# A fused adaLN, state-space and mixture-of-experts layer: token-major state output, up products of the first group moved ahead, two low parts on VectorE, and one LayerNorm moved into the beginning

## The chip, the cores and the metric

The kernel runs on one core of one Trainium2 chip. The metric is device time in microseconds; three runs of the kernel before gave a median of 459.62 us (459.34 to 459.88). Lower is better. The engines are called PE (TensorE), DVE (VectorE), ACT (ScalarE), POOL (GpSimd) and SP (SyncE, which here only issues DMAs).

## The reference: what is computed

The input is x of 16 batches of 256 tokens by 128 channels. A small matrix gives six modulation vectors for each batch (shift, scale and gate of two halves). The first half is a LayerNorm, a state-space step with 64 states (a running product and a running sum along the tokens) and a projection back; the second is a LayerNorm and a mixture of 64 experts of width 64, of which every token takes its best 8, beside a shared expert.

```
h = layernorm(x) * (1 + ca) + sa
dA = exp(A * softplus(h @ Wd + bd));  dB = (dA - 1) / (A + 1e-6) * (h @ WB + bB)
Ct = exclusive cumprod(dA);  s = cumsum(dB / (Ct + 1e-6))
Y = (Ct * Ct * s) @ Wo.T + bo
x = x + ga * Y
h = layernorm(x) * (1 + cb) + sb
routed = sum over the 8 chosen experts of w_e * (silu(h @ W_up[e]) @ W_down[e])
x = x + gb * (silu(h @ Ws_up) @ Ws_down + routed)
```

Here ga and gb are gates with at least 0.25 of size, w_e the normalised sigmoids of the chosen affinities.

## The kernel before

**Tiles and groups.** Two batches make a group of GT = 512 tokens in TL = 4 tiles of 128; there are G = 8 groups. Two experts fill 128 partitions, so each group has 33 chunks: chunk 0 is the shared expert, chunks 1 to 32 (NR = 32) are pairs of experts. All weights stay in SBUF as a high and a low part (fp32r), and each product is made of three matmuls: low weights by high activations, high by high, high weights by low activations.

**A chunk's way.** `up` writes the hidden values of a chunk into one of RING = 4 PSUM banks (PE, lines 1576, 1577, 1580). ACT applies SiLU (`silu_part`, L533). DVE multiplies by the routing weights of the chunk's experts, spread over the partitions (`weigh`, L993), into an SBUF ring `g_ring`. ACT rounds that to the high part (`hi_part`, L545), POOL subtracts to get the low part (`lo_part`, L422), and PE accumulates the three `down` matmuls (L1590, L1591, L1593) into `down_ps`. PE runs `up` six chunks ahead of `down`.

**Turns.** Everything is written out by hand. `turn(g)` runs the chunks of group g at steps j = 3 to 35 on each engine, and at fixed steps (the tables `PE_NEXT`, `ACT_NEXT`, `DVE_NEXT`, `..._AHEAD`) it does pieces of the next group's second half and of the first half of the group after that. `turn(0)` and `turn(6)` are written out, turns 1 to 5 are one hardware loop, and the last group's chunks are written out behind it. Engines wait on semaphores only.

**The state output before.** At step 4 `state_out` multiplies the projection (stationary, 64 rows by 128) with the state `y_sb` (moving, 64 rows by 256 tokens) for both batches, which gives channels on partitions. ACT multiplies by the gate and adds the gated bias (`gate1`, L452) into `uT`, PE turns that back with four transposes (`residual1`, L1438), and DVE adds it to x (L880).

**The beginning.** Until about 55 us the first group goes alone through all of its steps. DVE's chain of small operations sets the pace: it runs group 0's state and router and, between them, group 1's state. PE fills its waits with transposes of the identity (`keep_busy`, `pulse`, L1530), each `pulse` waiting for a point (`beat`) in DVE's chain. The routing weights `cw` of the first four chunks are spread by PE (`spread_first`, L1551); those from chunk 5 on go out to DRAM (`cw_d`) and come back as `cw_b` by broadcasting DMAs on SP's queue, 512 KB for two chunks.

**The end.** After the last chunk of group 7, ACT scales, PE transposes, DVE adds and two DMAs store the output.

## Time and profile before

| what | value |
|---|---|
| median of three runs | 459.62 us (459.34 to 459.88) |
| the profiled execution: its own time | 458.6 us |
| its span, first to last instruction | 456.8 us |
| busy in the span: PE, DVE, ACT, POOL | 442.0, 378.2, 370.5, 361.6 us |
| instructions | 9416 |
| mean granted TensorE clock | 0.987 of full |
| DMA | 76.5 MB, mean 167 GB/s |

Some 1.8 us of the execution lie outside the span. "Busy" of PE counts a pipelined matmul from its start to its modelled end, so that neighbouring matmuls overlap; the pace of PE is read from the distance between their starts.

### The profile page before, as it was taken

How to read it: one execution, taken by the hardware profiler on the slowest of the kernel's cores; microseconds unless marked ns; L12 is line 12 of the kernel's file. 1: busy time of each engine (PE TensorE's matmuls, PEld its weight loads, DVE VectorE, ACT ScalarE, POOL GpSimd, SP SyncE). 2: the span in 40 equal slices, each digit the busy share in tenths (PEclk: the TensorE clock that was granted, in tenths of full speed). 3: DMA queues.
4: the chain of work that ended last, by engine and by line, in shares of the span. 5: the costliest groups of instructions: out<-in, count | busy, mean ns of one | idle time of the engine just before them, and what ended most of it. 6: DMA issues, size and time to landing. Idle time of an engine off the chain costs nothing.

```text
span 456.8 us, 9416 instructions
## 1 busy us (share of the span) xinstructions
PE 442.0 (97%) x2141; PEld 355.0 (78%) x2141; DVE 378.2 (83%) x1142; ACT 370.5 (81%) x742; POOL 361.6 (79%) x293
## 2 busy tenths in 40 slices
PE   8958899999999999999999999999999999999996
PEld 7747678877887878877887878877887878878884
DVE  6879878999889997999889988999889976845551
ACT  2735389878998889878988889878988889888884
POOL 2675187888878897888878797988879798879995
PEclk8898999999999999999999999999999999999999
DMA  7890397549753787549662976459662986379840
GB/s 176 189 249 3 79 213 195 149 123 243 186 168 88 206 199 208 142 111 242 190 176 65 235 195 190 138 136 240 164 184 64 246 234 179 98 196 242 222 112 23
DMA packets 45417, 76.50 MB, mean 167 GB/s; under 512 B 14528, under 2 KB 29136, under 8 KB 45392
## 3 DMA queue, kind: packets, MB, share of 16 engines
q1 hardware_dynamic: 42448, 75.42, 64.0%
q10 hardware_dynamic: 2944, 0.80, 0.8%
q8 instruction: 9, 0.15, 0.2%
q14 instruction: 16, 0.13, 0.1%
HBM read 73.05 MB, written 3.15 MB: 167 GB/s over the span
## 4 chain that ended last, share of the span: by engine, by line
PE 89%; DVE 6%; issue 1%; ACT 1%; DMA 1%; POOL 1%; POOLq 0%; DVEq 0%; ACTq 0%; SPq 0%
PE down_ps L1590 13%; PE down_ps L1593 13%; PE down_ps L1591 13%; PE up_ps L1576 12%; PE up_ps L1580 12%; PE up_ps L1577 12%; PE T_ps L1438 2%; PE Q_ps L1516 1%; PE up_ps L1530 1%; PE T_ps L1463 1%; PE Q_ps L1499 1%; PE Q_ps L1438 1%; DMA x_sb<-in_L_attn_x 1%; POOL g_lo L422 1%; PE T_ps L1564 1%
## 5 line engine op out<-in xcount | busy, mean ns | idle before, releaser
L422 POOL TENSOR_TENSOR g_lo<-g_ring,g_hi 128x512 fp32r<-128x512 f32 x256 | 329.2, 1312 | 64.5 <-ACT g_hi L545 62.1
L993 DVE TENSOR_TENSOR g_ring<-up_ps,cw_b 128x512 f32<-128x512 f32 x252 | 166.1, 683 | 45.6 <-ACT up_ps L533 26.5
L545 ACT CAST g_hi<-g_ring 128x512 fp32r<-128x512 f32 x256 | 156.9, 614 | 15.6 <-PE down_ps L1593 11.4
L533 ACT ACTIVATE up_ps<-up_ps 128x512 f32<-128x512 f32 x252 | 147.6, 586 | 2.8 <-PE up_ps L1580 1.3
L1590 PE MATMUL down_ps<-g_hi,down_lo 128*128 128x512 f32 x256 | 106.2, 415 | 0.0
L1593 PE MATMUL down_ps<-g_lo,down_hi 128*128 128x512 f32 x256 | 101.5, 396 | 0.4 <-POOL g_lo L422 0.3
L1591 PE MATMUL down_ps<-g_hi,down_hi 128*128 128x512 f32 x256 | 101.0, 394 | 0.0
L1576 PE MATMUL up_ps<-h_hi,up_lo 128*128 128x512 f32 x249 | 98.4, 395 | 0.8 <-DVE g_ring L989 0.8
L1580 PE MATMUL up_ps<-h_lo,up_hi 128*128 128x512 f32 x249 | 98.2, 395 | 0.0
L1577 PE MATMUL up_ps<-h_hi,up_hi 128*128 128x512 f32 x249 | 98.1, 394 | 0.0
L1593 PEld LDWEIGHTS down_ps<-g_lo,down_hi 128*128 128x128 f32 x256 | 48.1, 188 | 12.6 <-POOL g_lo L422 1.3
L1590 PEld LDWEIGHTS down_ps<-g_hi,down_lo 128*128 128x128 f32 x256 | 48.3, 188 | 11.0 <-issue 2.0
L1576 PEld LDWEIGHTS up_ps<-h_hi,up_lo 128*128 128x128 f32 x249 | 46.9, 188 | 12.4 <-issue 1.6
L1577 PEld LDWEIGHTS up_ps<-h_hi,up_hi 128*128 128x128 f32 x249 | 46.9, 188 | 11.0
L1580 PEld LDWEIGHTS up_ps<-h_lo,up_hi 128*128 128x128 f32 x249 | 46.8, 188 | 10.9
L1591 PEld LDWEIGHTS down_ps<-g_hi,down_hi 128*128 128x128 f32 x256 | 48.4, 189 | 8.7
L1530 PE MATMUL up_ps<-ident 128*128 128x128 f32 x117 | 20.3, 325 | 5.7 <-DVE p_sb L1296 1.6
L1530 PEld LDWEIGHTS up_ps<-ident 128*128 128x128 f32 x117 | 16.3, 168 | 8.4 <-DVE p_sb L1296 1.8
L405 POOL TENSOR_TENSOR down_lo<-stage,down_hi 128x1024 fp32r<-128x1024 f32 x4 | 9.4, 2366 | 8.3 <-ACT down_hi L600 5.3
L531 ACT ACTIVATE T_ps<-T_ps 128x512 f32<-128x512 f32 x8 | 4.7, 583 | 9.6 <-PE T_ps L1571 9.6
L489 ACT ACTIVATE xn<-x_sb,ln 128x128 f32 (+1 forms) x28 | 11.5, 483 | 0.8 <-DVE ln L774 0.5
L393 POOL TENSOR_TENSOR up_lo<-stage,up_hi 128x1024 fp32r<-128x1024 f32 x4 | 9.4, 2367 | 2.9 <-ACT up_hi L607 2.9
(297 smaller groups left out, 514.0 us busy)
## 6 DMA issues: line engine op xcount, KB each, us to landing
cw_b<-cw_d SPq DMA_DIRECT2D x252, 256.0 KB, 4.2
stage<-in_L_ffn_W_down SPq DMA_DIRECT2D x4, 512.0 KB, 7.1
x_sb<-in_L_attn_x SPq DMA_DIRECT2D x7, 256.0 KB, 4.5
out<-out_sb SPq DMA_DIRECT2D x7, 256.0 KB, 4.2
stage<-in_L_ffn_W_up SPq DMA_DIRECT2D x6, 256.0 KB, 4.8
cw_d<-cw_T SPq DMA_DIRECT2D x16, 64.0 KB, 2.1
stage<-in_L_ffn_W_up ACTq DMA_DIRECT2D x2, 256.0 KB, 5.1
wmod_sb<-in_L_wmod SPq DMA_DIRECT2D x1, 384.0 KB, 3.4
```

The source lines that it names most:

```text
L422: nc.gpsimd.tensor_tensor(g_lo[:, half_slot(ch)], g_ring[:, place_of(ch)], g_hi[:, half_slot(ch)].bitcast(fp32), ALU.subtract).then_inc(lo ...
L533: nc.scalar.activation(up_ps[slot(ch)][:], up_ps[slot(ch)][:], ACT.Silu).then_inc(s_done, 1)
L545: nc.scalar.copy(g_hi[:, half_slot(ch)], g_ring[:, place_of(ch)]).then_inc(hi_done, 1)
L993: nc.vector.tensor_tensor(g_ring[:, place_of(ch)], up_ps[slot(ch)][:], cw_b[:, q % SLOTS, place * GT:(place + 1) * GT], ALU.mult).then_inc ...
L1438: last = nc.tensor.transpose(dst[:, t * P:(t + 1) * P], src(t), ident[:])
L1530: nc.tensor.transpose(bank[:, 0:P], ident[:], ident[:])
L1576: nc.tensor.matmul(u[:], up_lo[:, ch, :], h2_hi[:], start=True, stop=False)
L1577: middle = nc.tensor.matmul(u[:], up_hi[:, ch, :], h2_hi[:], start=False, stop=False)
L1580: nc.tensor.matmul(u[:], up_hi[:, ch, :], h2_lo[:], start=False, stop=True).then_inc(up_done, 1)
L1590: nc.tensor.matmul(down_ps[:], down_lo[:, ch - 1, :], g_hi[:, half_slot(ch)], start=False, stop=False)
L1591: nc.tensor.matmul(down_ps[:], down_hi[:, ch - 1, :], g_hi[:, half_slot(ch)], start=False, stop=False)
L1593: nc.tensor.matmul(down_ps[:], down_hi[:, ch - 1, :], g_lo[:, half_slot(ch)], start=False, stop=ch == NC - 1).then_inc(down_done, 1)
```

## The change

**Token-major state output.** Each of the eight groups gets its own copy of the projection, already multiplied by the group's gates: POOL multiplies once (`Wo_scaled`, kept in two slots of `g_ring` that are not used yet), PE transposes eight times (`turn_Wo`), ACT copies. `state_out` then takes blocks of 128 tokens of `y_sb` as the stationary operand and moves the projection through, so that tokens lie on partitions. The transposes, `gate1` and `uT` are gone. The gated bias is spread over the partitions once (`spread_bo`, 16 small matmuls; four ACT copies into `bo_rows`), and POOL adds it to x for each group after LayerNorm 1 has read x (`add_bias`, at step 17 of a turn). DVE adds the state output to x in two halves. In the loop ACT copies the group's projection to `Wo_now` (`output_weights`, step 13).

**Beginning.** x of group 2 is loaded earlier, and its LayerNorm 1 moments and deviations are computed on DVE in the beginning, the deviations interleaved with those of group 0's LayerNorm 2; `turn(0)` leaves them out. The up products of chunks 4 to 7 run while DVE is in the router, that of chunk 8 between the spreads. ACT puts SiLU of chunks 1 to 7 into `g_ring`, so `weigh` of chunks 5 to 7 reads both operands from SBUF. The transposes for `cw_d` go ahead of the first spread, the two stores of `cw_d` go out on two queues, and the first pair of `cw_b` comes in four DMAs with a semaphore for each chunk.

**End.** The low parts of the last two chunks are made on DVE.

```diff
     FIRST = 2
+    EARLY_UP = 7
     TURN = 3
+    ENDING = 2
...
+        Wo_T = sb("Wo_T", [P, G, D])
+        Wo_now = sb("Wo_now", [P, D])
+        bo_rows = sb("bo_rows", [P, BATCH, D])
...
             sync.dma_start(WB_sb[:], WB).then_inc(WB_in, 16)
+            sync.dma_start(x_sb[:, 2], x_v[2]).then_inc(x_in[2], 16)
...
+                    nc.gpsimd.tensor_tensor(
+                        Wo_scaled, Wo_sb[:].unsqueeze(1).broadcast_to([P, G, 2, N]),
...
+            def add_bias(g):
+
+                pool.wait_ge(xn1_done, TL * (g + 1))
+                pool.wait_ge(bo_done, 1 if isinstance(g, int) and g < 2 else 4)
...
+                nc.gpsimd.tensor_tensor(x_sb[:, g].rearrange("p (h u) d -> p h u d", h=2),
...
+                                        ALU.add).then_inc(bias_done, 1)
...
+            add_bias(0)
             for k in range(2):
                 split_down(k)
...
+                    if not last and j == POOL_BIAS:
+                        add_bias(g + 2)
...
             split(3)
+            rates(1, down_ps)
             split_down(0)
-            rates(1, down_ps)
-            act.wait_ge(gates_done, 1)
-            act.wait_ge(y_ps, 1)
-            modulate_first(uT, Q_ps, GA, BOGA, u_done)
             split_down(1)
+            for n, (k, bank) in enumerate(((3, up_ps[3]), (1, Q_ps), (2, T_ps))):
+                act.wait_ge(bo_ps, n + 2)
+                nc.scalar.copy(bo_rows[:, 4 * k:4 * k + 4].rearrange("p b d -> p (b d)"), bank[:]).then_inc(bo_done, 1)
...
             def residual1(g):
-                dve.wait_ge(u_ps, g + 1)
-                mark(nc.vector.tensor_tensor(x_sb[:, g].rearrange("p t d -> p (t d)"),
-                                             x_sb[:, g].rearrange("p t d -> p (t d)"), Q_ps[:], ALU.add))
+                dve.wait_ge(y_ps, g + 1)
+                dve.wait_ge(bias_done, g + 1)
+                for half in (1, 0):
+                    tiles = slice(half * TL // 2, (half + 1) * TL // 2)
...
             first_step_size()
+            dve.wait_ge(x_in[2], 16)
+            moments1_a(2)
             decay_and_next_step_size()
-            dve.wait_ge(gates_done, 1)
-            dve.wait_ge(y_ps, 1)
-            modulate_first(uT, T_ps, GA, BOGA, u_half)
+            dve.wait_ge(y_done, 1)
             decay_a(1, down_ps)
+            residual1(0)
             decay_rest(1)
-            residual1(0)
             moments2_a(0)
...
             moments2_b(0)
+            moments1_b(2)
...
+            for ch in range(NC - ENDING, NC):
+                last_lo_part(G - 1, ch)
             finish_last(G - 1)
...
             def norm1(g, bank=T_ps):
+                pe.wait_ge(sum_read, 2 * g)
...
-                for half in range(2):
-                    rows = slice(half * N, (half + 1) * N)
-                    last = nc.tensor.matmul((Q_ps, T_ps)[half][:, half * S:(half + 1) * S], Wo_T[rows, :], y_sb[rows, :],
-                                            start=True, stop=True)
+                if not isinstance(g, int):
+                    pe.wait_ge(wo_done, g - 1)
+                for u in range(TL // 2):
+                    for half in range(2):
+                        rows = slice(half * N, (half + 1) * N)
+                        weights = Wo_T[rows, g, :] if isinstance(g, int) else Wo_now[rows, :]
+                        last = nc.tensor.matmul((Q_ps, T_ps)[half][:, (half * TL // 2 + u) * P:(half * TL // 2 + u + 1) * P],
+                                                y_sb[rows, u * P:(u + 1) * P], weights, start=True, stop=True)
                 last.then_inc(y_ps, 1)
...
+            def turn_Wo(bank, g0, g1):
+
+                for g in range(g0, g1):
+                    last = nc.tensor.transpose(bank[:, (g - g0) * D:(g - g0 + 1) * D],
+                                               Wo_scaled[:, g].rearrange("d h n -> d (h n)"), ident[:])
+                return last
+
+            def spread_bo(k, bank):
+
+                for b in range(4):
+                    last = nc.tensor.matmul(bank[:, b * D:(b + 1) * D], mod[:, BOGA, 4 * k + b:4 * k + b + 1].broadcast_to([D, P]),
+                                            ident[:], start=True, stop=True)
+                last.then_inc(bo_ps, 1)
...
             pe.wait_ge(cw_done, 1)
+            pe.wait_ge(s_done, chunks(0, RING))
+            route(0, up_ps[3])
             spread_first(1, Q_ps)
-            route(0, up_ps[3])
...
             pe.wait_ge(dw_lo, NP)
             pe.wait_ge(rate_read, 1)
-            pe.wait_ge(g_done, 4)
             for j in range(TURN):
-                up(0, j + UP)
                 down(0, j)
```

PE, before, from the router's end to the first turn (`cw` is the routing weights, `gsh` and `dsh` the shared expert's operands). The third product of each `up` writes with the line 1580:

```order
L1530 MATMUL Q_ps<-ident 128x128 x28
L1551 MATMUL Q_ps<-ident,cw 64x128 x8
L1523 MATMUL up_ps<-ident,cw 128x128 x2
L1551 MATMUL T_ps<-ident,cw 64x128 x8
L1551 MATMUL Q_ps<-ident,cw 64x128 x8
...
L1580 MATMUL up_ps<-h_lo,up_hi 128x512
L1551 MATMUL T_ps<-ident,cw 64x128 x8
...
L1580 MATMUL up_ps<-h_lo,up_hi 128x512
L1586 MATMUL down_ps<-gsh_hi,dsh_lo 128x512
```

The same place on PE in the changed kernel, where the `up` rows of chunks 4 to 7 stand ahead of the eight fillers:

```order
L1670 MATMUL up_ps<-h_lo,up_hi 128x512
L1616 MATMUL Q_ps<-ident 128x128 x8
L1595 MATMUL up_ps<-ident,cw 128x128 x2
L1637 MATMUL Q_ps<-ident,cw 64x128 x8
L1637 MATMUL T_ps<-ident,cw 64x128 x8
L1637 MATMUL Q_ps<-ident,cw 64x128 x8
...
L1670 MATMUL up_ps<-h_lo,up_hi 128x512
L1637 MATMUL T_ps<-ident,cw 64x128 x8
L1676 MATMUL down_ps<-gsh_hi,dsh_lo 128x512
```

Seven `up` products now stand ahead of the router's end instead of three, and of the five that stood between the router's end and the third `down` only chunk 8's is left.

PE around the state output of a turn, before:

```order
L1580 MATMUL up_ps<-h_lo,up_hi 128x512
L1499 MATMUL Q_ps<-y_sb,Wo_T 128x256
L1499 MATMUL T_ps<-y_sb,Wo_T 128x256
L1590 MATMUL down_ps<-g_hi,down_lo 128x512
...
L1580 MATMUL up_ps<-h_lo,up_hi 128x512
L1438 MATMUL Q_ps<-ident,uT 128x128 x4
```

And in the changed kernel:

```order
L1670 MATMUL up_ps<-h_lo,up_hi 128x512
L1574 MATMUL Q_ps<-Wo_T,y_sb 128x128
L1574 MATMUL T_ps<-Wo_T,y_sb 128x128
L1574 MATMUL Q_ps<-Wo_T,y_sb 128x128
L1574 MATMUL T_ps<-Wo_T,y_sb 128x128
L1680 MATMUL down_ps<-g_hi,down_lo 128x512
```

Two products of 256 columns became four of 128, and the four transposes of `uT` one step later are gone.

DVE in the beginning, from the state of group 0 to the moments of its second LayerNorm, before:

```order
L1241 TENSOR_TENSOR y_sb<-V_ps,Ct 128x256
L735 TENSOR_SCALAR uT<-T_ps,mod 128x256
L811 TENSOR_SCALAR V_ps<-down_ps,A 128x256
L812 TENSOR_SCALAR n_sb<-V_ps 128x256
L816 SCALAR_TENSOR_TENSOR V_ps<-n_sb,V_ps 128x256
L880 TENSOR_TENSOR x_sb<-x_sb,Q_ps 128x512
```

And in the changed kernel:

```order
L1306 TENSOR_TENSOR y_sb<-V_ps,Ct 128x256
L862 TENSOR_SCALAR V_ps<-down_ps,A 128x256
L863 TENSOR_SCALAR n_sb<-V_ps 128x256
L934 TENSOR_TENSOR x_sb<-x_sb,T_ps 128x256
L934 TENSOR_TENSOR x_sb<-x_sb,Q_ps 128x256
L867 SCALAR_TENSOR_TENSOR V_ps<-n_sb,V_ps 128x256
```

The gating on DVE is gone, the addition to x is split, and one operation of group 1's decay has moved behind it.

## Rows read from the trace of the kernel before

**Rows 1.** The page: busy time of the engines, and the costliest group on POOL.
```profile
PE 442.0 (97%) x2141; PEld 355.0 (78%) x2141; DVE 378.2 (83%) x1142; ACT 370.5 (81%) x742; POOL 361.6 (79%) x293
...
L422 POOL TENSOR_TENSOR g_lo<-g_ring,g_hi 128x512 fp32r<-128x512 f32 x256 | 329.2, 1312 | 64.5 <-ACT g_hi L545 62.1
```

**Rows 2.** Windows: busy us (x instructions) per engine, PE clock, DMA share, GB/s.
```profile
36.00:39.00 3.00, 2.92 (x15) 2.48 (x14) 2.57 (x10) 1.64 (x4) 1.87 (x1) 0.54 0.00 0
111.00:162.00 51.00, 51.00 (x241) 41.10 (x240) 46.01 (x138) 44.55 (x92) 42.42 (x35) 1.00 0.63 169
```

**Rows 3.** Timeline of PE, steps 4 and 5 of turn 1: start us, us.
```profile
111.80 0.40 PE L1580 MATMUL up_ps<-h_lo,up_hi 128*128 128x512 f32 x1
112.13 0.48 PE L1499 MATMUL Q_ps<-y_sb,Wo_T 64*128 64x256 f32 x1
...
113.10 0.39 PE L1591 MATMUL down_ps<-g_hi,down_hi 128*128 128x512 f32 x1
...
114.03 0.39 PE L1580 MATMUL up_ps<-h_lo,up_hi 128*128 128x512 f32 x1
114.26 0.60 PE L1438 MATMUL Q_ps<-ident,uT 128*128 128x128 f32 x4
...
114.93 0.39 PE L1591 MATMUL down_ps<-g_hi,down_hi 128*128 128x512 f32 x1
```

**Rows 4.** Timeline of the beginning, 16 to 34 us: group 0's state to its LayerNorm 2.
```profile
16.05 0.49 DVE L1169 TENSOR_SCALAR V_ps<-Q_ps,A 128x256 f32<-128x256 f32 x1 [1.41 <-PE Q_ps L1489]
...
27.05 0.42 DVE L1241 TENSOR_TENSOR y_sb<-V_ps,Ct 128x256 f32<-128x256 f32 x1
...
29.24 0.53 ACT L482 ACTIVATE down_ps<-down_ps,bBr,rA 128x256 f32<-128x256 f32 x1
...
31.20 0.68 DVE L880 TENSOR_TENSOR x_sb<-x_sb,Q_ps 128x512 f32<-128x512 f32 x1
...
31.93 0.29 DVE L887 BATCH_NORM_STATS2 stats<-x_sb 128x6 f32<-128x128 f32 x1
...
33.25 0.29 DVE L894 BATCH_NORM_AGGREGATE V_ps<-stats 128x2 f32<-128x6 f32 x3
```

**Rows 5.** Timeline, 36 to 56 us: the router to the first turn.
```profile
36.44 0.60 DVE L730 TENSOR_SCALAR xn<-x_sb,ln 128x128 f32<-128x128 f32 x2
...
47.33 0.60 DVE L968 TENSOR_TENSOR cw<-ez,V_ps 128x256 f32<-128x256 f32 x1
...
47.98 1.09 PE L1551 MATMUL Q_ps<-ident,cw 128*64 128x128 f32 x16 [0.40 <-DVE cw L968]
...
49.12 0.69 DVE L989 TENSOR_TENSOR g_ring<-g_ring,Q_ps 128x512 f32<-128x512 f32 x1 [0.47 <-PE Q_ps L1551]
...
52.37 0.96 DVE L857 RECIPROCAL V_ps<-V_ps 128x128 f32<-128x128 f32 x1
52.63 7.38 SPq L326 DMA_DIRECT2D cw_b<-cw_d  x10
...
54.98 0.47 PE L1576 MATMUL up_ps<-h_hi,up_lo 128*128 128x512 f32 x1 [0.81 <-DVE g_ring L989]
```

**Rows 6.** Timeline of DVE, 56 to 62 us: the first chunks weighed with `cw_b`.
```profile
57.58 1.29 DVE L993 TENSOR_TENSOR g_ring<-up_ps,cw_b 128x512 f32<-128x512 f32 x2 [0.87 <-DMA cw_b<-cw_d]
59.82 1.29 DVE L993 TENSOR_TENSOR g_ring<-up_ps,cw_b 128x512 f32<-128x512 f32 x2 [0.95 <-DMA cw_b<-cw_d]
```

**Rows 7.** DVE and POOL in timelines near 261 us; then a group of all turns.
```profile
261.51 1.09 DVE L866 TENSOR_TENSOR_SCAN s_sum<-dB,zeros 128x256 f32<-128x256 f32 x1
...
259.50 2.56 POOL L422 TENSOR_TENSOR g_lo<-g_ring,g_hi 128x512 fp32r<-128x512 f32 x2 [1.14 <-ACT g_hi L545]
...
L844 DVE TENSOR_TENSOR_SCAN Ct<-dA,zeros 128x255 f32<-128x255 f32 x7 | 4.8, 683 | 0.0
```

**Rows 8.** Timeline of PE at the end: the last down products.
```profile
450.40 0.40 PE L1591 MATMUL down_ps<-g_hi,down_hi 128*128 128x512 f32 x1
...
452.17 0.50 PE L1593 MATMUL down_ps<-g_lo,down_hi 128*128 128x512 f32 x1 [0.27 <-POOL g_lo L422]
```

More of the change, by code:

```diff
@@ L324, in spread_weights @@
                 rows = cw_d[bass.ds(g, 1)].rearrange("o (h c) t -> (o h) (c t)", h=2)
+                if isinstance(g, int) and g == 0 and q == FIRST:
+                    for place in range(PAIR):
+                        for h in range(2):
+                            sync.dma_start(cw_b[h * F:(h + 1) * F, q % SLOTS, place * GT:(place + 1) * GT],
+                                           rows[h:h + 1, (q * PAIR + place) * GT:(q * PAIR + place + 1) * GT].broadcast_to(
+                                               [F, GT])).then_inc((first_in, cw_in[q % SLOTS])[place], 16)
+                    return
                 for h in range(2):
@@ L662, in turn @@
                     step(g, j)
-                    if j == following["gate1"]:
-                        gate1(g + 1)
+                    if not last and j == ahead["output_weights"]:
+                        output_weights(g + 2)
                     if j == following["normalise2"]:
@@ L682, in turn @@
                         finish(g)
-            for j in range(TURN):
-                step(0, j)
             turn(0)
@@ L1340, in _ @@
                 weigh(0, ch)
-            for k in range(2, G):
+            for k in range(3, G):
                 dve.wait_ge(x_in[k], 16)
@@ L1573, in up @@
             def up(g, ch):
[L1574 removed]
+                if isinstance(g, int) and g == 0 and ch - RING <= EARLY_UP:
+                    if ch > RING:
+                        pe.wait_ge(s_done, chunks(0, ch - RING))
+                else:
+                    need(pe, g_done, routed(g, ch - RING))
                 u = up_ps[slot(ch)]
```

154 lines of the change are left out of this document (100 added, 54 removed).

## The prediction, written before the changed kernel ran

> **What bounds the kernel now.** I read the page's busy times first: PE is busy for 442.0 of 456.8 us, the other three for 362 to 378 [rows 1]. The windows then separate the stages. In a window of one turn PE is busy for all 51 us at the full clock, while DVE has 5, ACT 6 and POOL 9 us free [rows 2]. The timeline of PE in that turn shows plain steps: from the product at 113.10 to that at 114.03 are four products, so one costs (114.03 - 113.10) / 4 = 0.2325 us [rows 3]. From the first turn on, time is what PE has in its queue. The beginning is different: there DVE's chain of small operations sets the pace, and PE reaches its first steady `up` at 54.98 us, after waiting for a product of DVE [rows 5]. The end has one wait of PE for POOL's low part [rows 8]. So I price three stages: the beginning by its chain, a turn by PE's rows, the end by its last wait.
>
> **The beginning, first half: group 0's state to its second LayerNorm.** Before, `y_sb` ends at 27.47 (27.05 + 0.42), the addition to x starts at 31.20, and the moments start at 31.93 [rows 4]. Between them lie the state output, its gating on two engines, and the transposes. In the changed kernel DVE goes from `y_sb` into `decay_a`, whose input from ACT (`rates`, at 29.24 before [rows 4]) is now ahead of the weight pieces and is done by about 27.1. So `decay_a` runs at 27.5 to 28.5, and the state output, started at 27.6 with about 1.0 us of passes (priced below), is ready at about 28.8. Two halves of the addition and the moved decay operation take about 0.75 and 0.45, which puts the moments at about 30.05: 31.93 - 30.05 = 1.9 us gained. Group 2's aggregates are new on this chain; four such take about 0.4 us (three in 0.29 [rows 4]). Its deviations lie in the gaps of group 0's dependent chain, and its four `bn_stats` lie in the 1.41 us for which DVE waits at 16.05 [rows 4]; were that cover gone, they would cost about 0.9. Left are 1.5 us at `xn` (before at 36.44 [rows 5]). ACT has four copies and a weight piece to do before its half of `xn`; by my count it is ready at about 34.9, when the deviations are too, so I put nothing down for it, at most 1 us. The PE clock was at 0.54 between 36 and 39 us [rows 2], its lower level for most of that stretch; PE now has some 20 more small matmuls ahead of it. If the clock stays up, transposes and affinities win back about 0.3. I take **1.7 us** earlier at the end of the router: `cw` ends at 47.93 before [rows 5] and at about 46.2 then.
>
> **The beginning, second half.** After `cw` the transposes of `route` go first (0.4), then the first spread (about 1.1 [rows 5]). The first `weigh` thus comes 1.65 after `cw` instead of 1.2 (49.12 - 47.93 [rows 5]): shift 1.3. From there to the end of the first reciprocal of group 1's state DVE needs what it needed before, 53.3 - 49.1 = 4.2 (52.37 + 0.96 [rows 5]), so PE may start `down` of chunk 0 at about 46.2 + 1.65 + 4.2 = 52.0. PE's own queue up to there, `route`, four spreads of 1.0 and one `up` of 0.7, ends at about 51.4, so DVE decides. Before, PE stood at 54.98 with the `up` products of chunks 6, 7 and 8 still to do on the way to the same point; in the changed kernel they are done. Gain: 54.98 - 52.0 + 9 x 0.2325 = **5.1 us**.
>
> Against that stands a new dependence: PE goes faster than its data. `cw_b` is requested at 52.63 before [rows 5], 4.7 after `cw`; with `route` a spread earlier (1.0) and the two stores issued together (0.6) it is 3.1 after, at 49.3. The first pair was there at 57.58 and the second at 59.82 [rows 6], so now at about 54 and 56.6. DVE comes to chunk 5 at about 55.4 (shift 1.3 on the state behind the fourth `weigh`), to chunk 7 at 56.9 and to chunk 8 at 57.6, and PE needs chunk 8's at about 58.3. That would fit, were it not for POOL. Chunks 5 to 7 are weighed with both operands in SBUF. The rows show what such an operation costs beside POOL: a scan issued at 261.51, while POOL's pair of low parts ran until 262.06, took 1.09 us; a like scan that starts before POOL's takes 0.683 [rows 7]. It lost 0.4 of the 0.55 us that POOL still had to go. POOL's low part takes 1.31 [rows 1], and by my times chunk 5's low part starts just when chunk 7 comes up. I take 1.0 us lost on PE (bounds 0 and 2.4: no collision, or three of 0.8 each). Left for the beginning: 5.1 - 1.0 = **4.1 us**. The Trainium skill, page "SBUF — State Buffer", section "Who interferes with whom", says that VectorE instructions with two SBUF inputs contend with GpSimd instructions that read SBUF, and that who issues first holds the shared ports for the whole instruction. By the rule alone chunk 7 would wait up to a whole low part, 1.3 us, and the beginning would give 3.8; the scan in the trace agrees in kind.
>
> POOL's additions: the product for the projections falls between its gate work and its next weight piece, and `add_bias(0)` is done before 28 us, ahead of its reader.
>
> **A turn.** Removed: four transposes. From the product at 114.03 to that at 114.93 are two steps and the transposes: 0.90 - 2 x 0.2325 = 0.44 us, 0.109 each [rows 3]. Changed: the state output. It takes 113.10 - 111.80 - 0.465 = 0.835 us now, of which the two pairs of passes, from 112.13 on, take (0.97 - 0.23) / 2 = 0.37 each, and 0.1 goes to the change of shape [rows 3]. The four new products of 128 columns need eight passes. No row has that shape. Lower bound: both halves side by side, four pairs of 0.109, so 0.44 + 0.1 = 0.54. Upper bound: four pairs at today's 0.37, so 1.6. The nearest row in size is a transpose, also 128 columns through 128 columns: eight times 0.109 is 0.87, with the 0.1 0.97. Against 0.835 that is +0.14, so a turn becomes 0.44 - 0.14 = 0.30 us shorter (bounds: 0.73 shorter, 0.3 longer). Seven turns contain it: **2.1 us** (-2.1 to 5.1). The four rows of ACT and DVE that go or grow are cover: neither engine bounds a turn [rows 2]. `add_bias` gives POOL 1.3 us more in each turn. POOL waits 62.1 us in all for ACT's high part [rows 1], about 7 in a turn, so the low parts behind it catch up after some four chunks; if it were not so, each turn would lose up to 1.3.
>
> **The end.** Without a wait the last product would start four steps after 450.40, at 451.33; it starts at 452.17 [rows 8]. Two low parts of 0.7 on DVE, the first held up by POOL's last one, end at about 450.8, in time. Gain **0.8 us**. Should DVE's be as slow as POOL's, it is nothing.
>
> **Sum.** 4.1 + 2.1 + 0.8 = 7.0 us. The profiled execution took 458.6 us, 1.0 below the median of 459.62; a profiled one should show 451.6 and a span near 449.8. For the median: 459.6 - 7.0 = **452.6 us**.
>
> **Rivals.**
> 1. *State output at a bound.* If the halves overlap, seven turns give 3.0 more: 449.6. If a pair keeps 0.37, they give 4.2 less: 456.8. For the second speaks that a pair costs more than its columns explain; for the first, that both halves start together today.
> 2. *The beginning gives half back.* PE starts earlier but stands for `cw_b`, for DVE after the state, or for ACT's copies ahead of `xn`; all three are near in time. The beginning then gives 2: 454.7.
> 3. *The early work changes nothing.* If DVE and DMA, not PE's start, fix when chunk 9 can go on, only turns and end count: 456.7. Against it: DVE waited for DMA at chunks 5 and 7, and the DMA starts 3.3 us earlier.
> 4. *POOL becomes the bound, slower.* `add_bias` reads a repeated operand; if it or its place holds low parts so that PE waits in each turn, the point from which it decides is 7.0 / 7 = 1.0 us in each turn above what POOL's slack absorbs. At the full 1.3 per turn: 452.6 + 9.1 = 461.7. Against it: 7 us free in a turn.
>
> **How the numbers follow.** The forecast, 451.0 to 454.2 by its own range, gets 0.56; rival 1 gets 0.10 on its fast and 0.08 on its slow side, rival 2 0.16, rival 3 0.06, rival 4 0.04. The range 449.9 to 455.4 leaves out the outer part of rival 1, rival 3 and rival 4, about 0.2. Within 0.2% (0.9 us, about what a measurement can tell) of 459.6 I see 0.02, slower 0.04, faster 0.94.
>
> **What would show it.** The profile after should show `cw` ending at 46.2, the first `down` at 52.0, the distance between the state outputs of neighbouring turns 0.3 shorter than before, four pairs of passes 0.2 apart, no wait of PE for POOL at the end, and near 57 to 59 us a `weigh` that takes longer than 0.7 us. A low clock over the up products of chunks 4 to 7, or PE standing at chunk 8's bank, would prove the beginning wrong; a wait of PE for POOL in the turns would prove the whole wrong.

## The result, and the profile after

| | before | after |
|---|---|---|
| median | 459.61 us (459.34 to 459.88, 4 runs) | 451.86 us (451.39 to 452.7, 4 runs) |
| profiled execution, its span | 458.6, 456.8 us | 451.39, 449.6 us |

The changed kernel is faster: ratio 0.9838, 95% interval 0.9824 to 0.9852. The forecast was 452.6 us. Its three terms came out as follows, each counted on PE by the start of the third `down` product of chunk 20, which exists once in every group:

| stretch | before | after | gain | forecast |
|---|---|---|---|---|
| start to chunk 20 of group 0 | 88.25 | 83.68 | 4.57, of which 0.44 is the first turn's | 4.1 without the turn |
| six distances between turns | 50.96, 50.97, 50.97, 50.96, 50.95, 49.16 | 50.97, 50.93, 50.54, 50.54, 50.52, 48.76 | 1.71, with the first turn's 2.15 | 2.1 |
| last distance | 46.56 | 46.56 | 0 | 0 |
| chunk 20 of group 7 to the last product | 13.38 | 12.55 | 0.83 | 0.8 |
| sum | | | 7.1 | 7.0 |

The sum is right and so is each line of it, but two of the lines, the start and the distances between turns, are right by errors that cancel. The table of distances shows one of them at once: the first two turns gained nothing, the later ones 0.40 to 0.43 us each and not the forecast 0.30.

The page after, with the busy times and the two windows that answer to [rows 1, 2]:

```profile
PE 439.6 (98%) x2156; PEld 353.6 (79%) x2156; DVE 378.7 (84%) x1151; ACT 367.8 (82%) x739; POOL 371.3 (83%) x300
...
L458 POOL TENSOR_TENSOR g_lo<-g_ring,g_hi 128x512 fp32r<-128x512 f32 x254 | 327.4, 1316 | 49.9 <-ACT g_hi L590 47.9
```
```profile
36.00:39.00 3.00, 2.21 (x14) 1.52 (x14) 2.62 (x9) 1.29 (x3) 2.97 (x2) 1.00 0.00 0
111.00:162.00 51.00, 51.00 (x240) 40.51 (x239) 47.09 (x139) 43.93 (x92) 44.04 (x36) 1.00 0.66 174
```

PE still fills a turn; POOL's wait for ACT fell from 62.1 to 47.9 us, which is mainly where the eight `add_bias` (10.4 us in all) went; the granted clock from 36 to 39 us is 1.00 where it was 0.54.

**The state output**, PE in the loop, in the form of [rows 3]:

```profile
107.62 0.40 PE L1670 MATMUL up_ps<-h_lo,up_hi 128*128 128x512 f32 x1
107.95 0.37 PE L1574 MATMUL Q_ps<-Wo_now,y_sb 64*128 64x128 f32 x1
107.95 0.37 PE L1574 MATMUL T_ps<-Wo_now,y_sb 64*128 64x128 f32 x1
108.16 0.27 PE L1574 MATMUL Q_ps<-Wo_now,y_sb 64*128 64x128 f32 x1
...
108.27 0.27 PE L1574 MATMUL Q_ps<-Wo_now,y_sb 64*128 64x128 f32 x1
...
108.38 0.27 PE L1574 MATMUL Q_ps<-Wo_now,y_sb 64*128 64x128 f32 x1
...
108.59 0.50 PE L1680 MATMUL down_ps<-g_hi,down_lo 128*128 128x512 f32 x1
108.93 0.39 PE L1681 MATMUL down_ps<-g_hi,down_hi 128*128 128x512 f32 x1
```

There are four pairs of passes, both halves side by side: the second stands 0.21 behind the first, the third and fourth 0.11 behind the one before. By the sum of the prediction the state output takes 108.93 - 107.62 - 0.465 = 0.845 us, where it took 0.835. So the four transposes are gone at practically no price.

**The beginning**, DVE, in the form of [rows 4, 5]:

```profile
27.16 0.42 DVE L1306 TENSOR_TENSOR y_sb<-V_ps,Ct 128x256 f32<-128x256 f32 x1
...
29.71 0.87 DVE L943 BATCH_NORM_STATS2 stats<-x_sb 128x6 f32<-128x128 f32 x4
...
34.65 0.60 DVE L781 TENSOR_SCALAR xn<-x_sb,ln 128x128 f32<-128x128 f32 x2
34.95 0.91 ACT L624 ACTIVATE xn<-x_sb,ln 128x128 f32<-128x128 f32 x2
```
```profile
45.52 0.60 DVE L1024 TENSOR_TENSOR cw<-ez,V_ps 128x256 f32<-128x256 f32 x1
...
50.79 0.96 DVE L908 RECIPROCAL V_ps<-V_ps 128x128 f32<-128x128 f32 x1
...
55.05 1.28 DVE L1048 TENSOR_TENSOR g_ring<-g_ring,cw_b 128x512 f32<-128x512 f32 x2
57.32 0.98 DVE L1048 TENSOR_TENSOR g_ring<-g_ring,cw_b 128x512 f32<-128x512 f32 x1 [0.99 <-DMA cw_b<-cw_d]
58.22 0.68 DVE L1052 TENSOR_TENSOR g_ring<-up_ps,cw_b 128x512 f32<-128x512 f32 x1
60.13 1.29 DVE L1052 TENSOR_TENSOR g_ring<-up_ps,cw_b 128x512 f32<-128x512 f32 x2 [1.24 <-DMA cw_b<-cw_d]
```

The moments start at 29.71 (forecast 30.05). DVE's half of `xn` starts 1.79 us earlier than before, but ACT's half ends at 35.86 where it ended at 37.32, only 1.46 earlier; `cw` ends at 46.12 (forecast 46.2), 1.81 earlier. So the stretch from ACT's `xn` to `cw` became 0.35 us shorter, about the 0.3 that the forecast gave to the clock; no run changes the clock alone.

Chunks 7 and 9 are weighed only when `cw_b` has landed, and chunk 7 then lies beside a row of POOL's low parts:

```profile
56.46 6.74 POOL L458 TENSOR_TENSOR g_lo<-g_ring,g_hi 128x512 fp32r<-128x512 f32 x5 [1.29 <-ACT g_hi L590]
```

PE, at the first `down` and at the two places where it then stands:

```profile
51.42 0.50 PE L1676 MATMUL down_ps<-gsh_hi,dsh_lo 128*128 128x512 f32 x1
...
58.18 0.40 PE L1686 MATMUL down_ps<-g_lo,down_hi 128*128 128x512 f32 x1
58.95 0.50 PE L1666 MATMUL up_ps<-h_hi,up_lo 128*128 128x512 f32 x1 [0.38 <-DVE g_ring L1052]
59.29 0.39 PE L1667 MATMUL up_ps<-h_hi,up_hi 128*128 128x512 f32 x1
...
60.21 0.39 PE L1686 MATMUL down_ps<-g_lo,down_hi 128*128 128x512 f32 x1
60.88 0.50 PE L1666 MATMUL up_ps<-h_hi,up_lo 128*128 128x512 f32 x1 [0.28 <-DVE g_ring L1052]
61.22 0.39 PE L1667 MATMUL up_ps<-h_hi,up_hi 128*128 128x512 f32 x1
```

The first costs 59.29 - 58.18 - 0.465 = 0.65 us, the second 61.22 - 60.21 - 0.465 = 0.54, together 1.2. A third, smaller stop lies at the transposes of the next `xn`, where PE's weight load waits for ACT:

```profile
63.58 0.14 PEld L1508 LDWEIGHTS T_ps<-ident,xn 128*128 128x128 f32 x1 [0.24 <-ACT xn L527]
```

**The first two turns.** Aligned at chunk 20, PE runs through turns 1 and 3 alike up to the transposes that end a group and then falls 0.40 us behind. The cause lies 5 us earlier on DVE. First the scan that makes `Ct` in turn 0 (DVE, POOL), then in turn 3:

```profile
96.69 1.69 DVE L895 TENSOR_TENSOR_SCAN Ct<-dA,zeros 128x255 f32<-128x255 f32 x1
```
```profile
96.54 2.93 POOL L458 TENSOR_TENSOR g_lo<-g_ring,g_hi 128x512 fp32r<-128x512 f32 x2 [0.57 <-ACT g_hi L590]
```
```profile
248.96 0.68 DVE L895 TENSOR_TENSOR_SCAN Ct<-dA,zeros 128x255 f32<-128x255 f32 x1
```
```profile
248.99 1.74 POOL L458 TENSOR_TENSOR g_lo<-g_ring,g_hi 128x512 fp32r<-128x512 f32 x1 [0.77 <-ACT g_hi L590]
```

In turn 0 the scan starts 0.15 us behind a low part of POOL (in turn 1 0.10 behind, with 1.74 us) and takes 1.0 longer than alone. In turn 3 it starts 0.03 us ahead, takes its plain 0.68, and it is POOL's low part that takes 1.74 instead of 1.31. Before, all seven scans took 683 ns [rows 7].

**The end**, in the form of [rows 8]:

```profile
442.69 1.78 DVE L1071 TENSOR_TENSOR g_lo<-g_ring,g_hi 128x512 fp32r<-128x512 f32 x2 [0.80 <-ACT g_hi L590]
```
```profile
444.80 0.40 PE L1681 MATMUL down_ps<-g_hi,down_hi 128*128 128x512 f32 x1
445.04 0.40 PE L1686 MATMUL down_ps<-g_lo,down_hi 128*128 128x512 f32 x1
```

The low parts end at 444.47 and PE no longer waits.

### The profile page after: what moved, and what is told of

Its sections match the earlier page's. It is cut to its first block, busy times and chain, and to the rows that moved or that the text cites. A ratio compares the mean times of both kernels' runs of the same rounds, so it can differ in the third digit from the quotient of the medians.

```text
span 449.6 us, 9498 instructions
## 1 busy us (share of the span) xinstructions
PE 439.6 (98%) x2156; PEld 353.6 (79%) x2156; DVE 378.7 (84%) x1151; ACT 367.8 (82%) x739; POOL 371.3 (83%) x300
## 4 chain that ended last, share of the span: by engine, by line
PE 86%; DMA 4%; SPq 4%; DVE 2%; POOL 1%; ACT 1%; issue 1%; DVEq 0%
PE down_ps L1680 13%; PE down_ps L1686 13%; PE down_ps L1681 13%; PE up_ps L1666 12%; PE up_ps L1670 12%; PE up_ps L1667 12%; PE T_ps L1508 2%; DMA stage<-in_L_ffn_W_down 2%; DMA cw_b<-cw_d 1%; PE Q_ps L1588 1%; PE T_ps L1534 1%; POOL up_lo L410 1%; PE Q_ps L1574 1%; SPq L307 1%; DMA bias_sb<-in_L_ffn_expert_biases 1%; DMA cw_d<-cw_T 1%
## 5 line engine op out<-in xcount | busy, mean ns | idle before, releaser
L458 POOL TENSOR_TENSOR g_lo<-g_ring,g_hi 128x512 fp32r<-128x512 f32 x254 | 327.4, 1316 | 49.9 <-ACT g_hi L590 47.9
L1052 DVE TENSOR_TENSOR g_ring<-up_ps,cw_b 128x512 f32<-128x512 f32 x249 | 163.8, 683 | 44.2 <-ACT up_ps L578 25.9
L578 ACT ACTIVATE up_ps<-up_ps 128x512 f32<-128x512 f32 x249 | 145.7, 585 | 1.7
L1667 PEld LDWEIGHTS up_ps<-h_hi,up_hi 128*128 128x128 f32 x249 | 46.9, 188 | 10.8
L1616 PE MATMUL up_ps<-ident 128*128 128x128 f32 x113 | 18.4, 318 | 1.9 <-POOL minus_one L376 1.5
L527 ACT ACTIVATE xn<-x_sb,ln 128x128 f32 (+1 forms) x28 | 11.5, 483 | 1.0 <-DVE ln L825 1.0
L533 ACT ACTIVATE xn<-x_sb,ln 128x128 f32 (+1 forms) x28 | 11.5, 489 | 0.0
```

The source lines that it names most:

```text
L458: nc.gpsimd.tensor_tensor(g_lo[:, half_slot(ch)], g_ring[:, place_of(ch)], g_hi[:, half_slot(ch)].bitcast(fp32), ALU.subtract).then_inc(lo ...
L527: nc.scalar.activation(xn1[:, t], x_sb[:, g, t], ACT.Identity, scale=ln1[:, 0, t:t + 1], bias=ln1[:, 1, t:t + 1]).then_inc(xn1_done, 1)
L578: nc.scalar.activation(up_ps[slot(ch)][:], up_ps[slot(ch)][:], ACT.Silu).then_inc(s_done, 1)
L1052: nc.vector.tensor_tensor(g_ring[:, place_of(ch)], up_ps[slot(ch)][:], cw_b[:, q % SLOTS, place * GT:(place + 1) * GT], ALU.mult).then_inc ...
L1616: nc.tensor.transpose(bank[:, 0:P], ident[:], ident[:])
L1667: middle = nc.tensor.matmul(u[:], up_hi[:, ch, :], h2_hi[:], start=False, stop=False)
```

## The experiments

Each was timed against the kernel before on its own chip; a time is best read by its ratio. Ratios are less sharp than the distances in the profiles, because the beginning varies from run to run (last section), so verdicts on tenths of a microsecond rest on the distances. Runs of one chip are told together.

### The scan one step earlier (scan_first)

```diff
-decay_d1=26, decay_d2=27, state_a=27
+decay_d1=26, decay_d2=26, state_a=27
```

> The changed kernel (451.9 us) with the scan that makes Ct put one step earlier, so that it follows directly on the operation that makes dA and no weigh stands between them. Theory A: the 0.40 us that PE lost in each of the first two turns come from that scan, which took 1.69 and 1.74 us there instead of 0.68, because it was issued 0.15 us after a low part of POOL had begun and both use SBUF. Issued some 0.5 us ahead of that low part it takes 0.68 in all six turns that have it, the first two distances between turns become 50.5, and the time falls by 0.8 to about 451.1. Theory B: the lost time of the two turns comes from ACT or from the transfers of cw_b, and the scan is long only because DVE is late: the scan gets short or not, but the first two distances stay near 50.9, and the time stays 451.9. If the weigh that is now 0.6 us later is what PE waits for, each turn loses and the time is over 452.5.

Measured: 451.53 us, ratio 0.9823 (0.9798 to 0.9847); distances 50.53, 50.55, 50.53, 50.55, 50.54, 48.76. DVE and POOL in turn 0:

```profile
97.82 0.69 DVE L895 TENSOR_TENSOR_SCAN Ct<-dA,zeros 128x255 f32<-128x255 f32 x1
```
```profile
98.12 1.47 POOL L458 TENSOR_TENSOR g_lo<-g_ring,g_hi 128x512 fp32r<-128x512 f32 x1 [0.56 <-ACT g_hi L590]
```

The scan is short, both lost 0.4 us came back, and no other turn lost any. Theory A is shown, by the distances; by time the gain of 0.8 us is not resolved, as the interval overlaps that of the changed kernel (0.9824 to 0.9852). The profiled run did not show it in its time either, since its beginning met the same thing elsewhere: `xn` on DVE lay beside a low part of the down weights, its two operations took 2.03 us instead of 0.60, and from `y_sb` to `cw` it took 20.30 us instead of 18.54.

```profile
35.11 2.03 DVE L781 TENSOR_SCALAR xn<-x_sb,ln 128x128 f32<-128x128 f32 x2
```
```profile
32.12 4.68 POOL L439 TENSOR_TENSOR down_lo<-stage,down_hi 128x1024 fp32r<-128x1024 f32 x2 [3.29 <-ACT down_hi L646]
```

### The scan a little later (scan_late)

```diff
                 settle()
+                link(nc.vector.memset(pad[:], 0.0))
                 nc.vector.memset(Ct[:, 0:1], 1.0)
```

> The changed kernel (451.9 us) with one tiny dependent memset of about 0.15 us put ahead of the scan that makes Ct, in every turn. Theory A (who issues first holds the SBUF path, and a low part of POOL begins 0.02 us behind the scan in the good turns): the scan now comes second in all six turns and takes about 1.7 us in each, PE loses 0.4 in four more turns, and the time rises by 1.6 to about 453.5. Theory B (the long scan is harmless): the scan may be long, but the distances of turns 3 to 6 stay at 50.5 and the time is 451.9 to 452.1.

Measured: 469.64 us, ratio 1.0208 (1.0181 to 1.0235). The six scans took 1.55, 1.60, 1.73, 1.73, 1.60 and 1.73 us, and PE loses 0.40 a turn at the same transposes and `up` as above: as theory A says. But the time is not the expected 453.5: the distances are 50.95, 55.70, 55.46, 54.14, 55.70, 49.13, and the 3.2 to 4.8 us more in each of four turns neither theory had. DVE where the hardware loop jumps back, and the DMA queues' lines:

```profile
158.32 0.68 DVE L1053 TENSOR_TENSOR g_ring<-up_ps,cw_b 128x512 f32<-128x512 f32 x1
162.10 1.29 DVE L1053 TENSOR_TENSOR g_ring<-up_ps,cw_b 128x512 f32<-128x512 f32 x2 [3.09 <-issue]
```
```profile
q14 instruction: 36, 0.29, 0.3%
```

At the loop's four jumps back DVE stands for 3.09, 2.86, 3.09 and 3.16 us; in three of them the profile shows nothing that it waits for, the 2.86 it puts down to a product of PE. And queue 14, which carries instructions, moved 36 packets and 0.29 MB where before and after it moved 16 and 0.13. What this points to, and what no run tests by itself, is that with one more dependent operation in it (a memset and the code of its wait) DVE's loop is too long to be kept, and its code is fetched anew in each turn. What the kernel loses beyond DVE's standstill, up to 1.7 us a turn, was not traced. The Trainium skill, page "Runtime: NRT & Kernel Launch", section "Instruction fetch mechanics", says that a taken branch whose target is outside the current window of instructions forces a fetch of the target before execution goes on; the rows agree with it.

### The first pair of cw_b in two DMAs (two_dmas)

```diff
-                if isinstance(g, int) and g == 0 and q == FIRST:
-                    for place in range(PAIR):
-                        ...four DMAs of 128 KB, a semaphore for each chunk
-                    return
```

> The changed kernel (451.9 us) with the first pair of cw_b requested by two DMAs of 256 KB instead of four of 128 KB, with one semaphore for the pair. What is tested is why PE stood 1.2 us at the up products of chunks 12 and 13. Theory A (transfers): chunks 7 and 9 are weighed when their cw_b lands, the queue stood nearly idle while the four small requests were issued (0.21 of its share from 49 to 52 us), and two requests fewer put every later pair 1.2 us earlier; chunk 7 is weighed near 56.3 instead of 57.3, PE loses 0.3 to 0.6 us less, and the time is 451.3 to 451.6. Theory B (the shared SBUF path, as the prediction had it): the transfers are not what counts, PE loses the same, 451.9. If the pair lands later than 55.05 as one transfer, DVE is late from chunk 5 on and the time is up to 452.9.

Measured: 451.96 us, ratio 0.9832 (0.9801 to 0.9863), by time alone no difference. From the end of `cw` to chunk 20 of group 0 PE took 37.10 us, and 37.09 in the combination below; in the eight profiles with four DMAs and the same beginning it took 37.3 to 38.3, in the mean 37.7 (two of them less 0.44 for what they add to turn 0). So both lie below all eight, by 0.6 us in the mean and by 0.2 from the lowest of them: a gain within theory A's 0.3 to 0.6, from two profiles.

What theory A says of chunk 7 did not come. Counted from the end of `cw`, its `weigh` started at 11.09 where it started at 11.20 after, not 1 us earlier, and took 1.09 us. In the combination below it could start at 10.41, and took 1.77:

```profile
58.63 1.09 DVE L1039 TENSOR_TENSOR g_ring<-g_ring,cw_b 128x512 f32<-128x512 f32 x1 [0.87 <-DMA cw_b<-cw_d]
```
```profile
57.68 6.73 POOL L451 TENSOR_TENSOR g_lo<-g_ring,g_hi 128x512 fp32r<-128x512 f32 x5 [1.29 <-ACT g_hi L583]
57.74 1.77 DVE L1039 TENSOR_TENSOR g_ring<-g_ring,cw_b 128x512 f32<-128x512 f32 x1 [0.19 <-DMA cw_b<-cw_d]
```

All three end 12.18 us after `cw`, as do, within 0.01, six more of the profiles, among them scan_first's, which started at 10.82 and took 1.36. Over this stretch an earlier landing brings nothing, because POOL's first low part, which starts 10.34 us after `cw` in each of these profiles, keeps chunk 7 to the same end. The gain is at chunk 9: it is weighed 13.31 and 13.54 us after `cw` with two DMAs and 13.73 to 14.54 after it in the eight with four, and PE stops once where it stopped twice. In one profile with four, scan_first's with chunk 9 at 13.73, the second stop had all but gone as well.

### The early up products late again (late_ups)

```diff
-            for ch in range(4, EARLY_UP + 1):
-                up(0, ch)
             for i in range(18, 20):
...
+            up(0, 4)
             pe.wait_ge(g_done, 2)
             spread_first(4, T_ps)
+            for ch in range(5, EARLY_UP + 2):
+                up(0, ch)
```

> The changed kernel (451.9 us) with the up products of chunks 4 to 7, and their SiLU on ACT, moved from the router back to between and behind the spreads. The prediction's own account: PE's queue up to the first down grows by four ups of 0.70 us, 2.8 us, from 51.4 to about 54.2; the two waits for late data at chunks 12 and 13 (1.2 us together) go in exchange, and 1.6 to 2.8 us are lost: 453.5 to 454.7. The rival that the early work changes nothing, because DVE and the transfers fix when chunk 9 can go on: 451.9 to 452.3.

Measured: 457.26 us, ratio 0.995 (0.9924 to 0.9977). From `cw` to chunk 20 PE took 44.30 us, 6.7 more than after; in exchange the turns did not meet the scan's collision (50.52 to 50.55 throughout). The rival that the early work changes nothing had fallen with the 4.1 us that the beginning gave. But more than the expected 2.8 was lost, and the trace says that the edit was not a plain undoing: ACT does the SiLU of chunks 4 to 7 ahead of the first high parts, so that POOL's first low part started only at 56.81 us, PE waited 1.03 and 0.72 for POOL, and two of three `weigh` stood behind low parts (1.76 us each):

```profile
56.70 4.04 DVE L1050 TENSOR_TENSOR g_ring<-g_ring,cw_b 128x512 f32<-128x512 f32 x3
```

How much the early products alone are worth is therefore open; 6.7 us is too much for them, and the 2.8 is an estimate from PE's queue.

### Four transposes in each turn (transposes)

```diff
+                        if j == following["state_out"] + 1:
+                            need(pe, g_done, routed(g, j + UP - RING))
+                            for t in range(TL):
+                                nc.tensor.transpose(up_ps[slot(j + UP)][:, t * P:(t + 1) * P], ident[:], ident[:])
                         up(*at(g, j + UP))
```

> The changed kernel (451.9 us) with four transposes of the identity put back into each of the seven turns, at the step where those of uT stood; their result is overwritten and nobody waits for them. If the turns are bound by what PE has in its queue, each distance between turns grows by 4 x 0.109 = 0.44 us, and the time by 3.1 to about 455.0. If the removed transposes were hidden behind waits, nothing changes: 451.9. In the first two turns, where PE loses 0.40 us to a late DVE, part of the 0.44 may be hidden in that loss.

Measured: 455.14 us, ratio 0.9898 (0.9878 to 0.9919); distances 51.38, 51.01, 51.00, 51.01, 50.96, 49.17. The later turns are 0.41 to 0.47 longer than after. The second gained back its collision (its scan took 0.68), as the expectation had for possible. Apart from the collisions turns are bound by PE's queue, and the removed transposes were worth their 0.44.

### The state output's products twice (pairs_twice)

```diff
-                for u in range(TL // 2):
+                for u in list(range(TL // 2)) * (2 if not isinstance(g, int) or g > 0 else 1):
```

> The changed kernel (451.9 us) with the four products of the state output issued twice in each of the seven turns, with the same result. This measures what one pair of passes of the two halves costs. At the 0.11 us that separate neighbouring ones in the trace after, the eight passes added (four pairs) cost 0.44 us a turn, 3.1 in all: 455.0. At the 0.37 us of a pair before, which was the upper bound, they would cost 1.5 a turn and 10.4 in all: 462.3. At 0.22, the value that the prediction took for two passes of one product one behind the other, 0.87 a turn and 6.1 in all: 458.

Measured: 454.34 us, ratio 0.9897 (0.9877 to 0.9917); distances 51.36, 50.99, 50.98, 50.97, 50.96, 49.23, so 0.44 a turn. A pair of passes costs 0.11 and no more. The rest of the 0.845 us, 0.4, belongs to the change of shape (0.1 each ahead of the first pair, behind it, behind the last and at the first `down` product), and it does not grow with the number of pairs.

### POOL's addition twice (bias_twice)

```diff
+                if not isinstance(g, int) or g > 1:
+                    nc.gpsimd.tensor_tensor(spare..., x_sb[:, g]..., bo_rows..., ALU.add)
                 nc.gpsimd.tensor_tensor(x_sb[:, g]...
```

> The changed kernel (451.9 us) with a second addition of the same size and operands on POOL beside add_bias, into a spare tile that nobody reads, in the six turns that have it. If POOL's slack in a turn (it waits 47.9 us in all for ACT) absorbs add_bias, it absorbs 1.3 us more, and the time is 451.9 to 452.5. If rival 4 of the prediction is right in kind, low parts come late and PE waits in each of the six turns, up to 1.3 each: up to 459.7.

Measured: 467.02 us, ratio 1.0205 (1.016 to 1.025); distances 53.96, 51.44, 51.29, 53.84, 53.82, 49.53. The slack does not absorb it, and the time is above even the 459.7 that was given as the most: in turn 0 POOL has no pause from `add_bias` on until 98.8 us. That PE waits for a low part is the smallest part (0.2 to 0.3 at a time, five times in all). In every turn the scan takes 1.26 to 1.27 us, and PE loses 0.5 to 0.6 at a group's last transposes and the `up` behind them. The largest part is on DVE, in the three turns with 53.8 and more:

```profile
95.29 4.11 DVE L1038 TENSOR_TENSOR h_lo<-h2T,h_hi 128x512 fp32r<-128x512 f32 x1
```
```profile
93.81 5.02 POOL L464 TENSOR_TENSOR g_lo<-g_ring,g_hi 128x512 fp32r<-128x512 f32 x4
```
```profile
99.45 0.50 PE L1663 MATMUL T_ps<-h_lo,up_hi 128*128 128x512 f32 x1 [1.65 <-DVE h_lo L1038]
```

`h_lo`, both of whose inputs lie in SBUF, takes 0.68 to 0.79 us in the changed kernel and 4.11 to 4.16 here: it gets its turn only when POOL's row of low parts ends. In the other three turns it came through after one low part (1.64 to 1.66). The Trainium skill, page "SBUF — State Buffer", section "Who interferes with whom", says that such a VectorE instruction contends with GpSimd's reads and that the one that issued first keeps the shared ports for its whole instruction; the scan's two orders agree with it in kind: behind POOL it lost 1.0 of the 1.15 us that POOL's low part had still to go, and ahead of POOL it cost the low part 0.43 of its own 0.65. Here the loser waited for three instructions of the winner, not for one.

### A weight piece moved in the beginning (split_later)

```diff
-            split_down(2)
             normalise_first(ln2_done, ln2, xn2, xn2_done)
...
             hand_over_tokens(0)
+            split_down(2)
```

On POOL, the second and third low parts of those weights go behind `xn2_half` and behind `h2_lo`.

> The changed kernel (451.9 us) with one weight piece moved on two engines in the beginning: on ACT the third rounding of down weights goes behind the rounding of h2 (into a gap of 1.3 us), so that ACT's half of xn no longer stands behind it, and on POOL the second and third low parts of those weights go behind DVE's half of xn. Two things are tested. ACT's xn started at 34.95 where DVE's started at 34.65: now both start together, and the router ends 0.3 us earlier. And in two of the other runs the weights landed later, POOL's low part lay beside DVE's xn, and that took 1.77 us instead of 0.35 (or ACT's started 1.7 us late): now neither can happen, and the time from y_sb to cw is 18.3 us or less in every profile (18.54 in the changed kernel's, 20.3 in one other). The median falls by 0.3 to 1.0, to 450.9 to 451.6. The rival: the rounding and the low parts only move into the way of h2's low part or of the up products, and the router ends as late as before or later.

Measured: 452.85 us (451.4 to 455.49), ratio 0.9874 (0.9848 to 0.9901). From `y_sb` to `cw` the profile shows 18.21 us, 0.33 less than 18.54, as expected. The median did not fall, and several kernels with the old order also show 18.2, so whether the edit brings anything is open.

### Once more, and the combination (changed_again, scan_and_dmas)

> The changed kernel once more, on the chip of the three that follow, as their base, and to see how much of its beginning varies from run to run. Expected is 451.9 us in ratio to the kernel before (0.983 to 0.985). If the beginning depends on when the weights land (in some of the other profiles the time from y_sb to cw was 0.5 to 1.8 us longer with the same code), the runs spread over some 2 us, and this profile may show another value than 18.54 for it.

> The changed kernel with the scan that makes Ct one step earlier and the first pair of cw_b in two DMAs, together. If what the two showed alone adds up (0.8 us in the first two turns, about 0.5 between cw and the tenth low part), it is 1.3 us faster than the changed kernel on this chip, 450.6, and its six distances between turns with a scan are 50.5 throughout. The rival: the chunks are weighed earlier, POOL's low parts shift, and another operation of DVE with both operands in SBUF falls behind a low part; then one of the distances or the beginning gives 0.4 or more back.

Measured, on one chip: the changed kernel 452.85 us, ratio 0.9848 (0.9823 to 0.9873); with both edits 450.66 us (448.98 to 451.51), ratio 0.9801 (0.9777 to 0.9826), faster than either kernel. Its distances are 50.49, 50.50, 50.53, 50.50, 50.51, 48.74. No run of either kernel lies in the other's range. Both gains are there together; expected were 1.3 us, and the medians are 2.2 apart. The two profiles are 2.2 apart too, 1.0 in the first two distances and 1.25 from `cw` to chunk 20, but the base was at the slow end of its range there (38.34 us, where the eight above have 37.7 in the mean), so the edits' own worth is nearer to 0.8 and 0.6. The changed kernel's own beginning varied: here chunk 7 waited 2.06 us for its DMA instead of 0.99.

### The last low parts back on POOL (end_on_pool)

```diff
-    ENDING = 2
+    ENDING = 0
```

> The changed kernel with the low parts of the last two chunks back on POOL. The prediction's step: PE waits for the last one as before, and the last product starts 0.8 us later, counted from the third last one (chunk 30's), so 452.7. The rival: DVE's two are as slow beside POOL's as POOL's own (one took 1.18 us), and nothing changes, 451.9.

Measured: 453.08 us, ratio 0.9862 (0.9837 to 0.9886); the last stretch is 13.43 us long (13.38 before, 12.55 after), 0.88 more, with PE's wait where it was:

```profile
445.87 0.40 PE L1681 MATMUL down_ps<-g_hi,down_hi 128*128 128x512 f32 x1
446.55 0.49 PE L1686 MATMUL down_ps<-g_lo,down_hi 128*128 128x512 f32 x1 [0.28 <-POOL g_lo L458]
```

### LayerNorm 1 of group 2 back in the first turn (norm1_in_turn)

```diff
-            moments1_a(2)
...
-            moments1_b(2)
...
-                deviation_step(k)
...
-            turn(0, ahead=dict(DVE_AHEAD, moments1_a=None, moments1_b=None, deviations1_a=None, deviations1_b=None))
+            turn(0)
```

> The changed kernel with the moments and deviations of group 2's LayerNorm 1 back in the first turn. The prediction took them to cost about 0.4 us in the beginning (four aggregates on DVE's chain, the rest in its waits) and to bring nothing in the first turn, which PE bounds: then the time from y_sb to cw is 0.4 shorter than 18.54, and the time is 451.5. If the first turn has no room for them on DVE (it is the turn in which DVE starts late), PE waits there, its distance grows beyond 51.0, and the time is 452 or more.

Measured: 454.43 us, ratio 0.9887 (0.986 to 0.9914). From `cw` to chunk 20 PE took 41.42 us, 3.9 more than after. Moments and deviations fill DVE from 61.1 to 64.7, between two `weigh`, and PE stands for the second:

```profile
65.48 0.50 PE L1661 MATMUL up_ps<-h_hi,up_lo 128*128 128x512 f32 x1 [2.56 <-DVE g_ring L1052]
```

The turns behind it show no collision. The forecast gave this part of the change a cost of 0.4 us and no gain. The cost did not show: from `y_sb` to `cw` this profile took 18.95 us, 0.4 longer than after and not 0.4 shorter, and profiles of like code differ by more than that. The gain did: without this part the early products would have lost most of theirs in the first turn.

## Why the prediction was right, and where it was not

**Right.** What bounds each stage; the shift at `cw` (46.12 for 46.2); that the clock would stay up there; a turn's transposes at 0.109 each, shown by putting them back; the end's 0.8, shown likewise; that POOL does not bound a turn with `add_bias` in it (PE waits for no low part in the turns after).

**The state output: right step, wrong size.** The forecast took a pass of 128 columns by itself at 0.109, eight times, and so 0.97 us (+0.14). It is 0.845 (+0.01). The two halves run side by side (0.11 a pair), and what it called the change of shape, 0.1, is 0.4. The mistake was in the reading of the rows before: from 0.835 it took 0.1 for the change and left 0.37 to each pair. With 0.4 for the change there too, which is an estimate, a pair of 256 columns cost (0.835 - 0.4) / 2 = 0.22, twice 0.11, and four pairs of half the length cost the same as two. The same mistake put its lower bound of 0.54 below what this order of products gives. A turn became 0.43 us shorter, not 0.30.

**The turns: a loss that the sum did not have.** Seven turns at 0.43 would give 3.0, not the 2.15 measured. Missing are 0.8 us, two collisions of 0.40. The prediction had a row for it, a scan of 1.09 us beside a low part [rows 7], and used it only for the beginning; in the turns it put DVE down as cover because DVE had 5 us free. Free time in the sum says nothing on an operation that starts 0.15 us on the wrong side of another. Two errors, -0.9 and +0.8, cancelled to 2.1.

**The first `down`: the step failed, with a small price.** It was said that DVE decides, at 52.0, with the end of its first reciprocal. The products started at 51.42, right behind the last spread, 0.33 us ahead of that reciprocal's end (50.79 + 0.96). The semaphore behind it is raised by an instruction of its own, and not by the reciprocal's end. PE's own queue, which the prediction had at 51.4, decided.

**What is lost behind it: right size, the forecast's cause for half of it.** The forecast put 1.0 us down for chunk 7's `weigh` beside POOL, and PE lost 1.2 at two places. The first, 0.65, has that cause: in nine profiles chunk 7 could start between 10.41 and 11.20 us after `cw`, and its `weigh` ended 12.18 or 12.19 after `cw` in all of them, behind POOL's low part. What the forecast did not have is how it got there. It saw chunk 7 come up in order, at 56.9; in fact DVE stood 0.99 us for `cw_b` first. Had the pair been there when DVE was free, about 10.2 us after `cw`, the `weigh` would have gone ahead of the low part; this is argued from the times, and no run shows it. The second place, 0.54, is a term that the forecast put at nothing: chunk 9's `cw_b` came late, by 1.24 us, and with two requests fewer PE did not stop there. The second pair was expected at 56.6 and came at 57.3. That SP took 2.42 us to issue the four small requests is not shown to be why: with two it came 10.4 and 11.1 us after `cw`, with four 10.8 to 12.3.

With 5.65 in place of 5.1 gained at the first `down` (54.98 - 51.42 + 2.09) and 1.2 lost, 4.45 would remain and 4.13 were measured. Of the last 0.3, 0.25 are the third stop, at the transposes of `xn`. So the start's 4.1 is +0.55 at the first `down` against 0.2 and 0.3 more lost behind it.

**LayerNorm 1** was priced at its cost alone. Its gain is not a term of a comparison with before, where PE came to that place later, but it is what let the 5 us be kept: put back into the first turn it cost 3.9 us there, because the cover that it had is gone once PE starts earlier.

**The rivals.** None came as written. The first (0.11 a pair) was right for the pairs and wrong for the sum. The second named the wait for `cw_b`, at a higher price than it had. The fourth, POOL as the bound, is nearer than "7 us free in a turn" let it seem: one further operation of 1.3 us in each of six turns made the kernel 15 us slower, 11.6 of them in the six distances and 9.6 of those in the three turns where DVE's `h_lo` waited longest.

## What to carry to other kernels

Where two engines share a path, list the operations that use it and ask where they stand against each other at 0.1 us, not how busy either is; then move one to the safe side, as the scan here (0.8 us for one number in a table). When a stage is made to start earlier, everything that was hidden in front of it must be paid again: look for the longest run of other work between two operations that it will now wait for. A term that comes out right in the sum is not thereby shown; take its parts from distances between like points of like turns.

## What the runs showed of the hardware

- An operation of DVE with both inputs in SBUF, begun behind one of POOL's, took 1.0 us more, and 3.3 more (4.11 for 0.79) where POOL went on without a pause; in other turns of the same kernel it came through after one (1.64 to 1.66). Which of the two happens is open. Begun 0.03 us ahead of it, it took its plain time and POOL's took 0.43 more.
- Started 10.41 to 11.20 us after `cw`, behind a low part of POOL that began at 10.34, DVE's `weigh` of chunk 7 ended at 12.18 or 12.19 in each of nine profiles.
- One operation more in a hardware loop went with 2.9 to 3.2 us of standstill on its engine at each jump back, 3.2 to 4.8 on the kernel, and with more packets of an instruction queue (36 for 16).
- Two products of 64 rows, one in each half of PE, went side by side at 0.11 us per pair of passes of 128 columns, with 0.4 us for the change to them and back.
- The beginning is not the same from run to run. In 9 of 14 profiles `y_sb` ended at 27.4 to 28.0 us, in 5 at 29.1 to 29.5, where the 12 products that make the modulation vectors, from 6.1 us on, took 2.6 us instead of 1.5, at a granted clock of 1.00 in the profile's rows. Why is open.
